# A vision layer with routed experts: two stages made one pipeline of rounds, routing in batches of three tiles, scatter-adds that do not wait for each other

## The edit

One loop of 30 rounds, unrolled on every engine, takes the place of both stages. A round holds one tile of each step: patches, the attention, the projection, the router, and expert 0 up (11 rounds behind the patches) and down (12 behind). The banks of PSUM are handed on by a claim of the last reader.

Routing runs in six batches of three tiles. The rank of a token is taken within its batch, plus what was counted ahead; each of the eight routed experts has a region of its own in DRAM, so that a slot doesn't depend on later tiles. A batch is scattered as soon as it has slots. Blank rows, once written at the end of each region, take the place of zeroing the whole packed region.

In the group stage the rows of eight groups and the upward weights of three have buffers (two and two before), the outputs four (two), and a scatter-add waits only for its own input. The row indices come straight from the loaded rows. Weight and constant loads at the start are spread over two queues.

```diff
-GROUPS = (TOKENS + (EXPERTS - 1) * (P - 1)) // P
-AHEAD = 10
-EARLY_ROWS = 4
+GROUPS = (TOKENS + ROUTED * (P - 1)) // P
+REGION = TOKENS + P
+BLANK_ROW = ROUTED * REGION
+XN_LAG, QKV_LAG, QKT_LAG = 1, 2, 3
 SPREAD_LAG, SCORE_LAG, WEIGH_LAG = 6, 7, 8
+UP_LAG, DOWN_LAG = 11, 12
+BATCH = 3
+BATCHES = TILES // BATCH
+ROUNDS = TILES + DOWN_LAG
+PT_RING, W1_RING, XF_RING, OUT_RING, PR_RING = 3, 3, 8, 4, 4
+PROJECT = [WEIGH_LAG + 1 + last_pair(m) for m in range(TILES)]
+ROUTE = [r + 1 for r in PROJECT]
+RANK = [ROUTE[BATCH * b + BATCH - 1] + 1 for b in range(BATCHES)]
+BASE_ROUND = [max(f + DOWN_LAG, RANK[f // BATCH]) for f in range(TILES)]
...
 # TensorE
+            for r in range(ROUNDS):
+                scored, weighed = lagging(r, SCORE_LAG, PAIRS), lagging(r, WEIGH_LAG, PAIRS)
+                projected = in_round(PROJECT, r)
+                if r < TILES:
+                    conv(r)
+                if scored is not None:
+                    scores(scored, 0)
+                for m in projected[0:1]:
+                    project_o(m)
+                if (t := lagging(r, XN_LAG, TILES)) is not None:
+                    transpose_xn(t)
+                for m in in_round(ROUTE, r):
+                    route(m)
+                for b in in_round(RANK, r):
+                    count_ranks(b)
...
+                if (f := lagging(r, UP_LAG, TILES)) is not None:
+                    up_common(f)
+                if scored is not None:
+                    scores(scored, 1)
+                for m in projected[1:2]:
+                    project_o(m)
+                if weighed is not None:
+                    weigh_v(weighed, 0)
+                if (t := lagging(r, QKV_LAG, TILES)) is not None:
+                    project_qk(t)
+                    project_v(t)
...
+                if (f := lagging(r, DOWN_LAG, TILES)) is not None:
+                    down(f, 0, 0)
+                for m in projected[0:1]:
+                    transpose_xn2(m)
+                if weighed is not None:
+                    weigh_v(weighed, 1)
+                for m in projected[1:2]:
+                    transpose_xn2(m)
+                if (t := lagging(r, QKT_LAG, TILES)) is not None:
+                    transpose_qk(t)
...
 # VectorE
+                for b in in_round(RANK, r):
+                    slots(b)
+                    shares(b)
+                if r == RANK[-1]:
+                    plan_groups()
...
+                for f in in_round(BASE_ROUND, r):
+                    base(f)
+                for b in in_round(RANK[:-1], r + 1):
+                    choose(b)
...
 # GpSimd
+            def scatter(b):
+                pool.wait_ge(slots_ready, b + 1)
+                pool.wait_ge(rows_tagged, b + 1)
+                if b == 0:
+                    pool.wait_ge(ids_tagged, 1)
+                for t in range(b * BATCH, (b + 1) * BATCH):
+                    pool.indirect_dma_start(packed, bass.IndirectOffsetOnAxis(ap=SLOT[:, t:t + 1], axis=0),
+                                            XN2R[:, t * ROW:(t + 1) * ROW], None,
+                                            bounds_check=PACKED_ROWS - 1, oob_is_err=False).then_inc(scattered, 16)
...
-                pool.tensor_copy(ID[par][:, :], SLOT_ROWS[:, bass.ds(2 * n + 1, 1)].bitcast(I32)).then_inc(id_ready, 1)
-                pool.wait_ge(id_ready, n + 1)
                 pool.wait_ge(y_scaled, n + 1)
-                if kh >= 1:
-                    pool.wait_ge(y_added[1 - par], 16 * (half + par))
                 ride(pool)
-                pool.indirect_dma_start(out, bass.IndirectOffsetOnAxis(ap=ID[par][:, 0:1], axis=0), YR[par], None,
-                                        bounds_check=TOKENS - 1, oob_is_err=False,
-                                        compute_op=ALU.add).then_inc(y_added[par], 16)
+                pool.indirect_dma_start(out, bass.IndirectOffsetOnAxis(ap=XF[n % XF_RING][:, D + 1:ROW].bitcast(I32), axis=0),
+                                        YR[n % OUT_RING], None, bounds_check=TOKENS - 1, oob_is_err=False,
+                                        compute_op=ALU.add).then_inc(y_added[n % OUT_RING], 16)
...
 # SyncE, ahead of the groups
+            load_group_up(0)
+            sp.wait_ge(scattered, 16 * TILES)
+            sp.wait_ge(tails_stored, 16 * ROUTED)
+            sp.wait_ge(blank_stored, 16)
+            sp.wait_ge(conv_done, TILES)
+            load_group_rows(0)
```

More of the change, by code:

```diff
@@ L168, in vit_kernel @@
-        nk, ns = 2 * STEP_IMAGES * K3, STEP_IMAGES * TRIPLES * SEQ
[L169 to L174, removed]
+        EMBED = sb("EMBED", PT_RING * KC * P + KC * D)
+        PT = [EMBED[:, i * KC * P:(i + 1) * KC * P] for i in range(PT_RING)]
+        CW = EMBED[:, PT_RING * KC * P:PT_RING * KC * P + KC * D]
+        XF = [EMBED[:, i * ROW:(i + 1) * ROW] for i in range(XF_RING)]
@@ L311, in two_by_two @@
-        def two_by_two(e, step, lags, tiles, after=None, counts=None, start=0, outside=0):
-            counts = counts or [tiles] * len(lags)
-            last = max(lags)
-            end = max(lag + count for lag, count in zip(lags, counts))
-            first = max(last + 2, outside)
-            first += (tiles - first) % 2
-            assert start <= first < tiles <= min(lag + count for lag, count in zip(lags, counts))
-            for s in range(start, first):
-                step(0, stages(s, lags, counts))
-            with e.Fori(0, (tiles - first) // 2) as i:
-                for u in range(2):
-                    step(i, [first + u - lag for lag in lags])
-            for s in range(tiles, end):
-                step(0, stages(s, lags, counts))
-                if after:
-                    after(s)
@@ L333, in one_by_one, with images_of, tiles_of @@
-        def one_by_one(step, lags, tiles, after=None, counts=None, start=0):
-            counts = counts or [tiles] * len(lags)
-            for s in range(start, max(lag + count for lag, count in zip(lags, counts))):
-                step(0, stages(s, lags, counts))
-                if after and s >= tiles:
-                    after(s)
+        def images_of(a):
+            return slice(a * STEP_TOKENS, (a + 1) * STEP_TOKENS)
+        def tiles_of(a):
+            return -(-(a + 1) * STEP_TOKENS // P)
@@ L341, in vit_kernel, with in_ring @@
+        def in_ring(t, ring):
+            return 16 * (t // ring + 1)
         block = ctx.enter_context(nc.Block())
@@ L465, in _ @@
+            for ring in range(OUT_RING):
+                sp.wait_ge(out_stored[ring], 16 * len(range(ring, TILES, OUT_RING)))
+                sp.wait_ge(y_added[ring], 16 * len(range(ring, GROUPS, OUT_RING)))
         @block.tensor
@@ L467, in _, with claim, conv @@
             ident = const("ident")
-            def conv(i, k):
-                t, par, half = tile_at(i, k)
-                pe.wait_ge(patch_in[par], 16 * (half + 1))
-                if k >= 1:
-                    pe.wait_ge(h_added, t)
+            emptied = [None] * 8
+            def claim(b):
+                if emptied[b] is not None:
+                    pe.wait_ge(*emptied[b])
+            def conv(t):
+                if t == 0:
+                    pe.wait_ge(first_half, 32)
+                else:
+                    pe.wait_ge(patch_in[t % PT_RING], 16 * (t // PT_RING + (t % PT_RING > 0)))
+                claim(0)
                 for c in range(KC):
-                    last = pe.matmul(bank[0][:, 0:D], PT[par][:, c * P:c * P + P], CW[:, c * D:c * D + D],
+                    if t == 0 and c == KC // 2:
+                        pe.wait_ge(second_half, 32)
+                    last = pe.matmul(bank[0][:, 0:D], PT[t % PT_RING][:, c * P:c * P + P], CW[:, c * D:c * D + D],
                                      start=c == 0, stop=c == KC - 1)
                 last.then_inc(conv_done, 1)
+                emptied[0] = (h_added, t + 1)
             def transpose_tile(src, dst):
@@ new lines, in count_ranks @@
+            def count_ranks(b):
+                pe.wait_ge(tiles_counted, b + 1)
+                claim(0)
+                of = slice(b * BW, (b + 1) * BW)
+                pe.matmul(bank[0][:, 0:BW], const("before"), ONEHOT[:, of], start=True, stop=False)
+                last = pe.matmul(bank[0][:, 0:BW], const("ones"), AHEAD[:, of], start=False, stop=True)
+                if b == BATCHES - 1:
+                    last = pe.matmul(bank[0][:, BW:BW + EXPERTS], const("ones"), AHEAD[:, TE:TE + EXPERTS], start=True, stop=True)
+                last.then_inc(ranks_done, 1)
+                emptied[0] = (ranks_used, b + 1)
@@ new lines, in _ @@
+            pe.wait_ge(groups_ready, 1)
+            pe.wait_ge(experts_w_in, 16 * ROUTED)
+            for k in range(GROUPS + 1):
+                if k + 1 < GROUPS:
+                    transpose_group(k + 1)
+                if k < GROUPS:
+                    pe.wait_ge(w1_in[k % W1_RING], 3 * in_ring(k, W1_RING))
+                    pe.wait_ge(ffn_xt, k + 1)
```

(219 more changed lines are left out.)

1327 lines of the change are left out of this document (476 added, 851 removed).

## The computation

```python
h = conv16x16(x) + conv_b + pos                       # 2304 tokens x 192
n = layernorm(h)
q, k = layernorm(n @ Wq.T) * gq, layernorm(n @ Wk.T + bk) * gk
v = n @ Wv.T + bv
attn = softmax(q k^T / 4, over the queries)           # 36 tokens an image, 12 heads of 16
h = h + (attn v) @ Wo.T + bo + n
m = layernorm(h)
prob = softmax(m @ Ws + bs);  p = max(prob);  route = argmax(prob)
expert(e) = gelu(m @ W1[e] + b1[e]) @ W2[e] + b2[e]   # 192 -> 768 -> 192
h = h + where(route == 0, expert(0) * (p / p), p * expert(route) + (1 - p) * expert(0))
```

## Where the time went without the edit

| what | us |
|---|---|
| median of three runs (439.12 to 440.99) | 440.0 |
| the profiled execution | 438.75 |
| its span | 436.9 |
| TensorE busy in it | 392.9 (90%) |
| VectorE busy | 173.5 (40%) |
| ScalarE busy | 160.0 (37%) |
| GpSimd busy | 194.0 (44%) |

### One profiled run, no edit

One profiled execution on the slowest core, in us unless ns is written; L12 is line 12 of the kernel. 1 busy time (PEld: TensorE's weight loads), 2 busy tenths in 40 slices (PEclk: granted clock), 3 DMA queues, 4 the chain that ended last, 5 costly groups with the idle time before them and its releaser, 6 DMA issues.

```text
span 436.9 us, 10922 instructions
## 1 busy us (share of the span) xinstructions
PE 392.9 (90%) x3275; PEld 350.8 (80%) x3276; DVE 173.5 (40%) x598; ACT 160.0 (37%) x583; POOL 194.0 (44%) x325
## 2 busy tenths in 40 slices
PE   4899999999989999989999997169999999999990
PEld 4688887787777788889999996059898999999980
DVE  3666777667666444442232281013112112121120
ACT  1022322323222223446555551033554554544530
POOL 1768857767765454442112107700033334343343
PEclk9999999999995555558999999569999999999996
DMA  8735374654522113080000005314366566577620
GB/s 275 227 89 159 96 245 143 182 190 140 160 90 56 40 42 113 6 228 2 1 2 2 0 2 175 111 45 85 88 155 186 153 158 178 149 184 169 150 61 0
DMA packets 40010, 49.56 MB, mean 113 GB/s; under 512 B 10218, under 2 KB 31735, under 8 KB 39975
## 3 DMA queue, kind: packets, MB, share of 16 engines
q1 hardware_dynamic: 34951, 43.39, 34.0%
q0 software_dynamic: 5024, 5.72, 6.7%
HBM read 39.83 MB, written 10.27 MB: 115 GB/s over the span
## 4 chain that ended last, share of the span: by engine, by line
PE 52%; DMA 20%; issue 8%; another core or an unknown queue 5%; DVE 4%; POOL 3%; POOLq 1%; ACT 1%; DVEq 0%; SPq 0%; ACTq 0%
DMA out<-ARENA,ID 20%; PE score_banks L612 8%; PE score_banks L535 6%; PE bank L552 5%; PE bank L475 5%; PE bank L601 4%; PE bank L595 3%; PE score_banks L595 3%; PE bank L503 3%; PE bank L586 2%; PE bank L504 2%; PE bank L520 2%; PE bank L587 1%; PE bank L480 1%
## 5 line engine op out<-in xcount | busy, mean ns | idle before, releaser
L612 PE MATMUL score_banks<-W,ARENA 128*128 (+1 forms) x516 | 96.5, 335 | 4.6 <-issue 4.6
L612 PEld LDWEIGHTS score_banks<-W,ARENA 128*128 128x128 f32 x516 | 83.1, 190 | 9.2 <-issue 5.5
L1313 POOL DMA_INDIRECT out<-ARENA,ID x25 | 39.4, 1575 | 75.8 <-DMA out<-ARENA,ID 62.8
L475 PE MATMUL bank<-ARENA 128*128 128x192 f32 x216 | 41.2, 343 | 5.9 <-DMA ARENA<-in_conv_w 5.3
L475 PEld LDWEIGHTS bank<-ARENA 128*128 128x128 f32 x216 | 36.4, 198 | 6.6 <-DMA ARENA<-in_conv_w 5.0
L1192 POOL TENSOR_TENSOR VS<-V,R 108x384 f32<-108x384 f32 x32 | 26.9, 842 | 31.2 <-DVE R L896 31.1
L1155 DVE TENSOR_TENSOR ARENA<-score_banks,B 128x192 f32<-128x192 f32 x25 | 8.9, 358 | 73.1 <-PE score_banks L612 70.5
L535 PEld LDWEIGHTS score_banks<-QK,RINGS 48*108 48x108 f32 x512 | 32.6, 202 | 6.5 <-issue 6.3
L730 ACT ACTIVATE RINGS<-RINGS 108x288 f32<-108x288 f32 x32 | 14.2, 444 | 63.3 <-DVE RINGS L886 43.9
L778 ACT ACTIVATE ARENA<-bank,B1R 128x128 f32<-128x128 f32 x75 | 22.1, 366 | 39.4 <-PE score_banks L601 33.5
L535 PE MATMUL score_banks<-QK,RINGS 48*108 48x36 f32 x512 | 36.4, 291 | 0.0
(11 more groups left out here) (154 smaller groups left out, 817.9 us busy)
## 6 DMA issues: line engine op xcount, KB each, us to landing
W1R<-in_w SPq DMA_DIRECT2D x25, 384.0 KB
ARENA<-in_patches SPq DMA_DIRECT2D x18, 384.0 KB, 4.1
V<-v_rows SPq DMA_DIRECT2D x96, 54.0 KB
W<-in_w SPq DMA_DIRECT2D x9, 576.0 KB, 4.2
W1R<-in_w_rest SPq DMA_DIRECT2D x50, 96.0 KB
packed_tokens<-RINGS POOLq DMA_DIRECT2D x1, 2425.0 KB, 13.3
ARENA<-packed_tokens SPq DMA_DIRECT2D x25, 97.0 KB, 2.5
v_rows<-ARENA SPq DMA_DIRECT2D x18, 96.0 KB, 3.3
```

The lines of the kernel that those rows point to most:

```text
L475: last = pe.matmul(bank[0][:, 0:D], PT[par][:, c * P:c * P + P], CW[:, c * D:c * D + D], start=c == 0, stop=c == KC - 1)
L612: last = pe.matmul(bank[6 + par][:, 0:D], HT[par][:, c * P:c * P + P], W2[:, bass.ds((expert * FC + c) * D, D)], start=c == 0, stop=c == F ...
L1313: pool.indirect_dma_start(out, bass.IndirectOffsetOnAxis(ap=ID[par][:, 0:1], axis=0), YR[par], None, bounds_check=TOKENS - 1, oob_is_err=F ...
```

## Forecast, written ahead of the run

TensorE was taken to bound the kernel until the routing, and the group stage. 440 - 20 (clock) - 14 (sorting gap) - 6 (scatter-adds) + 4 (routing batches, waits, drain) = 404 us; range 385 to 424 us, 8 times in 10.

## On the chip

New time over old: 1.011, so slower.

| | median us | lowest to highest | ratio to before |
|---|---|---|---|
| before | 438.55 | 433.83 to 440.99 | 1 |
| changed | 443.25 | 439.73 to 2004.96 | 1.011 (1.006 to 1.016) |

The change makes the kernel 1.1% slower. Ratios leave out disturbed executions, such as the one of 2,005 us, while medians do not; the profiled execution of the changed kernel took 446.6 us, 3 us more than its median, with a mean granted clock of 0.923 where the undisturbed ones had 0.927 to 0.938. Its span is 444.7 us.

A forecast was written before the change was run, and what follows sets the result against it.

The forecast's parts named there:

- The clock should stay up for most of them: 20 us: Attention rounds: the common expert's products put there keep the clock up for most of them, 20 us less, not 33.
- Three tiles of expert 0 cover the last batch: 14 us of the gap: Token sorting: five of six routing batches are hidden, three tiles of common expert cover the last; 14 us less.
- Scatter-adds that do not wait: 6 us: End of the kernel: scatter-adds not waiting for each other leave one behind the last product, 6 us less.
- The group stage stays as it is: Group stage: stays bound by TensorE, 4.35 us from one scatter-add to the next, so no gain.
- Routing batches, waits and drain: 4 us lost: Six small routing batches on VectorE, more waits between engines in each round, longer pipeline drain: 4 us lost.
- The other side: chains longer than TensorE's work, 474 us: 18 attention rounds: VectorE, ScalarE, GpSimd chains outlast TensorE's work, 3 us more each, half clock stays; 474 us; slower 0.09.
- the main case: Whole kernel: the changed kernel takes 404 us against 440 us; chance of faster 0.88.

## Review

### Why the prediction was wrong

It said 404 us, 385 to 424 us, with a chance of 0.88 for faster. The kernel takes 443.25 us, 1.1% more than before.

**The main cause of the outcome.** TensorE has nearly as many matmul instructions in both kernels (3275 and 3297), so the change could gain only from the clock and from idle time, and the merged rounds made new idle time and brought the half clock back. In rounds 7 to 10 (44 to 102 us), the first with attention and still without expert 0, the scores have one pair of PSUM banks and little to stand between their two halves; TensorE stands four times, 1.8 us at most, 5.1 us in all, and the granted clock is 0.71 in the stretch where it was 1.00 before, which loses 16 us. Two useless products of 512 columns put into each of these stands, and nothing else, made the kernel 9 us faster (434.2 us) with the clock at 1.00 there; a second pair of banks there, 8 us (435.1 us); this and an earlier load of the position table together, 14 us (428.9 us, 1.4% faster than before). So the half clock in these rounds is the main cause, and filling or removing the stands takes most of it away; that the stands alone let the clock fall is not shown, as with both repairs it still fell to half at 46 us behind waits of 0.31 us at most.

Between the 36 us that the forecast took off and the 7.8 us by which the traced span grew lie 44 us: 13 on the clock (20 forecast, 7.3 measured), 15 on new waits in the rounds (4 forecast, 19.5 measured as idle time ahead of the first group, the sorting left out), 5.5 on the sorting, 2 on the end, and 7.5 on TensorE's busy time, which the forecast left as it was.

**The clock should stay up for most of them: 20 us.** With expert 0's products put into the attention rounds, the half clock should go in most of them. This is the step that failed. I read the half clock of the kernel before as a matter of what the rounds hold, small products alone, and put expert 0 beside them. The long half-clock stretch of 132 to 200 us did go, and with it 32.6 us of loss: from 102 to 180 us the changed kernel runs at 1.00, TensorE is idle for only 3.9 of 78 us, and a round takes 13.3 to 15.5 us. But I looked only at that stretch. In all, half clock cost 35.7 us in the kernel before, and 28.4 us in the changed one, 18.0 of them before 102 us, in rounds that ran at full clock until then. Whether TensorE stands between the products seems to count too: the kernel before did the same attention rounds in 8.4 us each at full clock, with two pairs of banks, and its own long stretch begins behind a stand of 1.1 us (129 to 130 us). I had the banks in the diff and did not price them. The Trainium skill, page TensorE: Matmul & The Clock Gate, section A second HAM failure mode: psum-queue depth-cycling, tells of a kernel in which TensorE idles briefly between groups of matmuls as it goes through PSUM banks, and its clock goes to and fro between the two levels. The trace agrees: 0.94, 0.50, 0.50 in the three windows of 4 us from the first stand on, though behind a stand of 1.7 us at 113 us it stays at 1.00.

**Three tiles of expert 0 cover the last batch: 14 us of the gap.** With the routing in batches, TensorE should hardly stand while the tokens are sorted. Half right. Its idle time in the sorting fell from 16.5 to 8.0 us, so 8.5 us. The scatter is covered, as forecast; what is left is a cost of the regions that I left out, the blank rows behind each of eight regions, 8.0 us on SyncE ahead of the first group's rows. With these writes given to three engines the stand, 7.9 us in the kernel they were added to, fell to 2.7 us.

**Scatter-adds that do not wait: 6 us.** The mechanism was right and the size off: the end behind the last product went from 11.3 to 7.1 us, 4.2 us.

**The group stage stays as it is.** Right: the 24 steps from the first group's products to the last's took 109.0 us before (310.1 to 419.1) and 110.3 us after (320.9 to 431.2). The 4.35 us that the forecast gives for one scatter-add to the next is the distance of the last few; these 24 steps take 4.5 us each.

**Routing batches, waits and drain: 4 us lost.** Far too little, and by size the term that missed most: 19.5 us of new idle time in the rounds. Beside rounds 7 to 10 there is round 16, where two tiles are projected beside the patches of a third: TensorE stands 2.8 us, then 1.8 us, then 2.2 us in the next round, and the clock falls behind the first and the last. From 180 to 208 us the changed kernel has 7.1 us idle and 6.0 us lost to the clock. With one projection there instead, added to the second pair of banks and the earlier table, expert 0's products of round 18 came 12 us earlier, though nearly 8 us of it were lost again by the first group, and the kernel took 424.6 us, not 428.9 (the intervals overlap). The late position table costs some 4 us more by the medians, 9 us by the ratios.

**The other side: chains longer than TensorE's work, 474 us.** The forecast rival, engines in fixed orders that hold each round longer than TensorE's work, was nearer in kind than the main case: the stands come from these orders. But chains don't hold the rounds as a whole: from 102 to 180 us TensorE is busy but for 3.9 us.

**What stays open.** With four repairs (the second pair of banks, the earlier table, one projection a round, the blank rows from three engines) the kernel takes 421.3 us, within the range that was forecast for the change but 17 us above its middle. By the trace of that run 18.5 us are still lost to half clock between 44 and 308 us, summed over windows of 2 us as busy time times one minus the clock; what each of these falls follows was not tried. Nor was it tried whether the stands or the little work around them let the clock fall in the first attention rounds, as the useless products change both.

### What to carry to other kernels

When two stages are merged, look not only at what fills the wait of the one, but at the rounds in which the partner isn't there yet or no longer: a buffer given to the partner is missing there. Here four stands of TensorE, 5.1 us in all, went with 16 us lost to the clock, and even useless products in them paid; read instructions per stretch and granted clock before busy time. And a layout that saves a wait (a region for each expert) brings its own preparation, whose place on a queue has to be priced too.

### What the runs showed of the hardware

The clock can fall behind short stands of TensorE, but their length alone does not tell when. In the traced execution of the changed kernel it fell to half behind stands of 1.8 us (at 50 and at 63 us), 0.8 us (81 us), 2.8 us (181 us) and 2.2 us (201 us), and it stayed at 1.00 behind stands of 0.7 us (96 us), 1.7 us (113 us), 1.1 us (144 us) and 1.8 us (194 us). Eight writes with a row number from memory took 8.0 us to issue on SyncE, 1.0 us each. And ScalarE, which now changes between exp and gelu in the rounds, loads 30 tables of 1.28 us where it loaded 4; its busy time rose from 160.0 to 186.9 us, though from 102 to 180 us, where the rounds do this, TensorE was idle for only 3.9 us.
